# Loops of three stages written out in a line, and a tile's first comparisons moved to the end of the chunk ahead

### What is the reference?

```python
x = x + attn(cond(x, mask, idx, idx_mask, u_prev, ...), ...)
x = x + ffn(cond2(x, language_ids, ...), gate_w, weight)

def cond(x, prior_mask, prior_indices, prior_index_mask, u_prev, ...):   # B=4, S=1024, D=512, 16 heads of 32
    Q, K, V = proj(Wq, bq), proj(Wk, bk), proj(Wv, bv)
    lam = LAMBDA_MAX * exp(-ALPHA * u_prev)
    scores = einsum('bhqd,bhkd->bhqk', Q, K) * scale
    bias = lam * where(prior_mask, 0.0, -1.0)
    dense_out = einsum('bhqk,bhkd->bhqd', softmax(scores + bias), V)
    # sparse: softmax over the 32 keys named for each query (idx: 1024 x 32)
    out = where(lam >= SPARSE_THRESHOLD, sparse_out, dense_out)
    return out @ Wo.T + bo

def attn(x, ..., rel_table):
    scores = (einsum('bhid,bhjd->bhij', Q, K) + einsum('bhid,ijd->bhij', Q, rel_table[rel_pos])) / sqrt(d)
    return einsum('bhij,bhjd->bhid', softmax(scores), V) -> @ Wo.T + bo
```

### What does the change do?

All turns of the prior's stage on SyncE, ScalarE, VectorE and TensorE, and all turns of both attentions on every engine that has them, are written out by the Python loop in place of the hardware loop; so the values in their waits and addresses are constants. GpSimd's loop of the prior's stage and the loops of the other blocks stay. In the prior's stage VectorE copies a tile's named keys and makes its first `LEAD` comparisons at the end of the chunk ahead (the first two tiles': ahead of the turns), where before it did so at the beginning of the tile's own chunk. The copy then waits for an earlier count of TensorE (that of the tile before last).

```diff
@@ prior_projection_block
-        n = EACH * (g % SECOND_CHUNK)
-        first, end = (n + ahead if n else 0), n + EACH + ahead
-        return [(k, j) for j in range(min(first, NSPARSE), min(end, NSPARSE))]
+        n = EACH * (g % SECOND_CHUNK) + ahead
+        return [(k, j) for j in range(min(n, NSPARSE), min(n + EACH, NSPARSE))]
@@ on SyncE, ScalarE, VectorE and TensorE
-                with sp.Fori(0, B - 1) as b:
+                for b in range(B - 1):
                     turn(b)
                 turn(B - 1, True)
@@ VectorE
-                def keys(it, k, tile):
-
-                    dve.wait_ge(same_used, it * (2 * NSPARSE) + (NSPARSE + NSAME))
-                    dve.tensor_copy(key_t[:, k, :], key1[:, bass.ds(tile, 1), :]).then_inc(key_ready, 1)
+                def begin(tile):
+
+                    if tile >= 2:
+                        dve.wait_ge(same_used, NSPARSE * (tile - 1) + NSAME)
+                    dve.tensor_copy(key_t[:, tile % 2, :], key1[:, tile, :]).then_inc(key_ready, 1)
+                    dve.wait_ge(key_ready, tile + 1)
+                    for j in range(LEAD):
+                        compare(tile // 2, tile % 2, j)
 
                 def turn(b, last=False):
-                    keys(b, 1, b * 2 + 1)
-                    dve.wait_ge(key_ready, b * 2 + 2)
                     for g in range(GT):
                         if g == SECOND:
                             split(b, 1)
                         if g == NEXT and not last:
                             split(b + 1, 0)
-                        if g == SECOND_CHUNK and not last:
-                            keys(b, 0, b * 2 + 2)
-                            dve.wait_ge(key_ready, b * 2 + 3)
                         for k, j in counts(g, LEAD, last):
                             compare(b + (1 - k), k, j)
+                        if g % SECOND_CHUNK == SECOND_CHUNK - 1 and not last:
+                            begin(2 * b + 2 + g // SECOND_CHUNK)
...
-                dve.tensor_copy(key_t[:, 0, :], key1[:, 0, :]).then_inc(key_ready, 1)
-                dve.wait_ge(key_ready, 1)
-                for j in range(NSPARSE):
+                begin(0)
+                for j in range(LEAD, NSPARSE):
                     compare(0, 0, j)
                 dve.wait_ge(cols_loaded, 16 * 4)
                 split(0, 0)
-                with dve.Fori(0, B - 1) as b:
+                begin(1)
+                for b in range(B - 1):
                     turn(b)
                 turn(B - 1, True)
@@ prior_attention_block (SyncE, ScalarE, VectorE, TensorE) and relative_block (GpSimd as well)
-                with pe.Fori(0, B - 1) as it:
+                for it in range(B - 1):
                     for u in steps(False):
                         step(it, u)
```

More of the change, by code:

```diff
@@ L296, in _ @@
                 split(0, 0)
-                with act.Fori(0, B - 1) as b:
+                for b in range(B - 1):
                     turn(b)
@@ L458, in _ @@
                 pe.wait_ge(w_lo_done, len(stages))
-                with pe.Fori(0, B - 1) as b:
+                for b in range(B - 1):
                     turn(b)
@@ L798, in _ @@
                     tile(0, tt)
-                with sp.Fori(0, B - 1) as it:
+                for it in range(B - 1):
                     for tt in range(4, NT + 4):
@@ L844, in _ @@
                     step(0, u)
-                with act.Fori(0, B - 1) as it:
+                for it in range(B - 1):
                     for u in steps(False):
@@ L904, in _ @@
                     step(0, u)
-                with dve.Fori(0, B - 1) as it:
+                for it in range(B - 1):
                     for u in steps(False):
@@ L1211, in _ @@
                     unit(0, r)
-                with pool.Fori(0, B - 1) as it:
+                for it in range(B - 1):
                     for r in range(AHEAD, NU + AHEAD):
```

### What did one profiled run look like?

One profiled execution on the slowest core, in us unless ns is written; L12 is line 12 of the kernel. 1 busy time (PEld: TensorE's weight loads), 2 busy tenths in 40 slices (PEclk: granted clock), 3 DMA queues, 4 the chain that ended last, 5 costly groups with the idle time before them and its releaser, 6 DMA issues. The chain is left out here.

```text
span 4214.2 us, 105752 instructions
## 1 busy us (share of the span) xinstructions
PE 3810.7 (90%) x33868; PEld 2863.2 (68%) x33868; DVE 2984.8 (71%) x5619; ACT 2564.0 (61%) x4634; POOL 961.9 (23%) x1390
## 2 busy tenths in 40 slices
PE   8999799999999969996999999999999996885995
PEld 4666677777777747774666666666666665764784
DVE  6654798998999953223888788878888885776234
ACT  3343687887888842222777777777777774443231
POOL 2223000000000000002444444444444441000245
PEclk9999899999999989997999999999999998996998
DMA  4445654564646423435999999999999995433469
GB/s 165 169 169 182 170 157 128 147 158 120 158 129 157 121 92 129 137 116 166 322 325 330 326 306 319 328 312 311 322 326 332 327 327 176 135 128 116 154 218 337
DMA packets 383878, 900.44 MB, mean 214 GB/s; under 512 B 68850, under 2 KB 138226, under 8 KB 383218
## 3 DMA queue, kind: packets, MB, share of 16 engines
q1 hardware_dynamic: 309970, 593.37, 43.6%
q0 software_dynamic: 71648, 297.32, 22.6%
q10 hardware_dynamic: 1728, 3.15, 0.2%
HBM read 503.99 MB, written 389.60 MB: 212 GB/s over the span
## 5 line engine op out<-in xcount | busy, mean ns | idle before, releaser
L1392 DVE CUSTOM_DVE_ANT_0 ab_scores<-ab_scores,ab_added 128x1024 f32<-128x1024 f32 x512 | 629.8, 1230 | 266.7 <-PE ab_scores L1472 212.5
L862 DVE CUSTOM_DVE_ANT_0 aa_scores<-aa_scores,aa_added 128x1024 f32<-128x1024 f32 x512 | 629.1, 1229 | 108.1 <-PE aa_scores L925 103.8
L829 ACT ACTIVATE aa_prob<-aa_scores,aa_negmax 128x1024 f32<-128x1024 f32 x512 | 570.6, 1114 | 146.2 <-DVE aa_negmax L862 139.1
L1329 ACT ACTIVATE ab_prob<-ab_scores,ab_negmax 128x1024 f32<-128x1024 f32 x512 | 570.7, 1115 | 121.1 <-DVE ab_negmax L1392 113.2
L1452 PE MATMUL ab_bank<-ab_ident,ab_prob 128*128 128x128 f32 x4096 | 624.0, 275 | 11.2 <-DVE ab_u_sb L1379 2.2
L1452 PEld LDWEIGHTS ab_bank<-ab_ident,ab_prob 128*128 128x128 f32 x4096 | 502.2, 141 | 133.1 <-DVE ab_u_sb L1379 33.2
L1460 PE MATMUL ab_bank<-ab_r,ab_q 128*128 128x384 f32 (+2 forms) x1152 | 520.3, 461 | 78.9 <-DVE ab_r L1361 22.6
L936 PE MATMUL aa_bank<-aa_ident,aa_prob 128*128 128x128 f32 x4096 | 534.2, 274 | 0.8 <-DVE aa_probT L879 0.8
L936 PEld LDWEIGHTS aa_bank<-aa_ident,aa_prob 128*128 128x128 f32 x4096 | 480.7, 141 | 72.0 <-issue 1.8
L1177 POOL DMA_DIRECT2D ab_added<-position_scores x512 | 274.5, 536 | 712.5 <-DMA position_scores<-ab_u_sb 538.6
L925 PE MATMUL aa_scores<-aa_k,aa_q 128*128 128x512 f32 x1024 | 372.9, 445 | 43.1 <-DMA aa_ident<-in_ident 16.7
(11 more groups left out here) (272 smaller groups left out, 6379.8 us busy)
## 6 DMA issues: line engine op xcount, KB each, us to landing
position_scores<-ab_u_sb SPq DMA_DIRECT2D x512, 132.0 KB, 5.7
aa_added<-prior_bias SPq DMA_DIRECT2D x128, 512.0 KB, 3.7
ab_added<-position_scores POOLq DMA_DIRECT2D x128, 512.0 KB, 7.9
position_scores<-ab_u_sb SPq DMA_DIRECT2D x512, 116.0 KB, 4.6
ab_added<-position_scores POOLq DMA_DIRECT2D x128, 448.0 KB, 6.0
position_scores<-ab_u_sb SPq DMA_DIRECT2D x512, 100.0 KB, 4.1
ab_added<-position_scores POOLq DMA_DIRECT2D x128, 384.0 KB, 5.4
position_scores<-ab_u_sb SPq DMA_DIRECT2D x512, 84.0 KB, 3.6
```

Of the source, the lines that this page charges most:

```text
L829: act.activation(prob[u % NP][:, :], scores[u % 2][:, :], ACT.Exp, bias=negmax[:, u % 4:u % 4 + 1], scale=-1.0, accum_out=den[:, tt % 2, h ...
L862: dve.tensor_tensor_reduce(out=dst[:, :], in0=dst[:, :], in1=added[tt % NADD][:, :], scale=-SCALE, scalar=3e38, op0=ALU.add, op1=ALU.min, ...
L1329: act.activation(prob[u % NP][:, :], scores[u % 2][:, :], ACT.Exp, bias=negmax[:, u % 4:u % 4 + 1], scale=-1.0, accum_out=den[:, tt % 2, h ...
L1392: dve.tensor_tensor_reduce(out=dst[:, :], in0=dst[:, :], in1=added[u % NADD][:, :], scale=-SCALE, scalar=3e38, op0=ALU.add, op1=ALU.min, a ...
```

### How fast was the old version?

| | |
|---|---|
| median of 3 runs | 4216.19 us (4215.41 to 4219.17) |
| the profiled execution | 4216.03 us, span 4214.2 us |
| TensorE (PE) busy | 3810.7 us, 90% of the span |
| VectorE (DVE) busy | 2984.8 us, 71% |
| ScalarE (ACT) busy | 2564.0 us, 61% |
| GpSimd (POOL) busy | 961.9 us, 23% |
| mean granted TensorE clock | 0.96 of full speed |
| DMA | 900.44 MB, mean 214 GB/s |

### What was expected?

TensorE was taken to bound the prior's stage, and code gaps to lie on the attentions' path. 9 + 1 + 15.2 + 12.4 + 1 = 38.6 us off 4216.2 gave 4177.6, predicted as 4178 us, 8 times in 10 between 4168 and 4193.

### Faster or slower?

Run time went down by 1.0%.

The changed kernel took 4174.66 us (median of 4 runs, 4170.66 to 4179.22), the kernel before 4217.51 us beside it: a ratio of 0.9899, with a 95% interval of 0.9882 to 0.9916, so 43 us less (35 to 50 us). The profiled execution has a span of 4177.6 us, 36.6 us under that of before.

What follows compares the result with a forecast made beforehand.

Steps and rivals of the forecast that it cites:

- The gaps lie on the path: Both attentions: VectorE and ScalarE stood still at the same moments as TensorE, so removing TensorE's gaps shortens the kernel.
- TensorE's waits for code: Score products at two backward jumps in each attention: 15.2 us and 12.4 us, gone once the loops are written out.
- The restart term: Both attentions: the restart of the pipeline after the jumps adds perhaps 1 us in total to the gain.
- No loss from straight code: Written-out turns run at the pace of looped ones, 98 against 99 VectorE additions in 200 us: no gain or loss.
- The lesser case: Second attention: if the nearly always busy DMA engines set its pace, the 12.4 us come back only in part.
- six gaps of 1.5 us: Prior's stage, chunk starts: TensorE waits for a first comparison made too late; the change removes all six, 9 us.
- the one ahead: Prior's stage: the wait ahead of the first turn, at most 2.5 us, of which 1 us was counted as gain.
- The six comparisons ahead of an eviction: Prior's stage: comparisons of 0.57 us each, 3.4 us, stay hidden, as TensorE has four banks and a group takes 4 us.
- The jump costs nothing in the prior's stage: Prior's stage: a chunk start at a loop edge waits no more than one in mid-turn, 1.5 us each.

### Why was the prediction right, and where its terms were off?

The prediction said 4178 us (4168 to 4193), faster by 38.6 us; 4174.7 us was measured, 43 us less (35 to 50 us). The main cause is the one it named: in both attentions every jump back of a hardware loop stopped the pipeline until the code had come in anew. In the trace of the kernel before, each such stop is a wait "issue" of the score product, one that ends with nothing the profile shows. These are the rows at the second jump of the first attention:

```profile
1001.63 0.28 ACT L821 ACTIVATE aa_rT<-aa_oT 128x128 f32<-128x128 f32 x1 [5.30 <-issue]
...
1002.77 1.21 PE L925 MATMUL aa_scores<-aa_k,aa_q 128*128 128x512 f32 x2 [7.46 <-issue]
...
1004.18 1.23 DVE L862 CUSTOM_DVE_ANT_0 aa_scores<-aa_scores,aa_added 128x1024 f32<-128x1024 f32 x1 [8.20 <-PE aa_scores L925]
```

While all three stood still, between 996 and 1001 us, both queues that bring code had packets:

```profile
q8 instruction: 1, 0.02, 1.7%
q14 instruction: 2, 0.02, 1.4%
```

The number hit the forecast more closely than its terms did. By the traces the prior's stage gave 2.7 us less than its term and the first attention 1.6 us less, while the second attention gave more, between 15.6 and 19.7 us where 12.9 was counted. That these cancel was luck.

Point by point:

- **The jumps are the cause.** With the turns written out in both attentions the first took 14 us less and the second 20 us less in the profiled execution. With three loops of one pass each in place of written-out turns, so with the loops' branches but no jump back, the first attention kept its length (1061.8 us against 1061.7) and the second came out 3.1 us longer, within the scatter of traces; the kernel's median was 8 us over that of the change, 4182.4 us, and a small cost of those branches stays open. With loops of half a turn, so six jumps in place of none, the first attention got 49.8 us longer, 8.3 us a jump. Register values in the waits are not the cause: a looped turn that ends without a jump back takes 262.5 us, no more than a written-out one.
- **The gaps lie on the path: right, but not only TensorE's.** The forecast read that VectorE and ScalarE stood still at the same moments. Each of them waits for code of its own: with TensorE's loops alone written out it stood still 5.2 us for ScalarE in place of its own 7.5, and the kernel gained nothing (4218 against 4215 us). With TensorE's loops alone put back into the changed kernel it took 4222 us, with ScalarE's alone 4190 us, against 4175.
- **A jump costs more than TensorE's wait for code.** The forecast counted TensorE's waits for code, 15.2 us in the first and 12.4 us in the second attention, and one more microsecond for all four restarts, 28.6 us. In the first attention a turn with a jump took 271.3 and 272.0 us and one without 262.5: 9.1 us a jump, of which 7.6 are the wait and 1.5 the restart of a chain in which VectorE began 8.2 us late. The restart term was under-sized: 1 us for four, measured about 1.5 us for one.
- **No loss from straight code: missed by 1.3 us a turn.** The forecast expected written-out turns to run at the pace of looped ones, from 98 against 99 additions in 200 us, which can't resolve 0.5%. Turns without a jump in the first attention take 263.5 to 264.0 us where ScalarE is written out and 262.4 to 262.5 us where it is looped, whatever the other engines do. It gave back 3.6 us over three turns and so hid most of the missing restart. Why ScalarE's written-out form is slower was not tested.
- **The second attention.** The lesser case was that busy DMA engines would swallow the gain. They did not: two kernels with all loops there (the one before, and the one with only the comparisons moved) took 1536.0 and 1532.6 us, three without a jump back there 1516.3, 1519.4 and 1520.3, so 15.6 us on average, more than the 12.4 us of waits. The scatter of 2 to 4 us between kernels with the same second attention is about as large as the restart.
- **The prior's stage: 7.3 us in place of 10.** The forecast took all of six gaps of 1.5 us away, and 1 us of the one ahead. But 0.26 us of each is no wait for a comparison: a chunk start with no comparison to wait for has the same 0.26 us, before and after. That row stood in the trace of the kernel before. The wait at the first chunk fell by 0.1 us only, since there the comparisons still follow the split of the tokens. With the comparisons moved and the loops kept the six gaps summed to 3.7 us (9.1 before, 1.8 with the whole change), so moving gave 5.4 us and writing out 1.9. Why writing out gave those 1.9 us was not tested.
- **The six comparisons ahead of an eviction did stay hidden:** no gap of TensorE over 0.5 us is left at a chunk's start or end after the first.
- **The jump costs nothing in the prior's stage** was right: with the comparisons moved and the loops kept, a chunk start at a loop edge waited 0.74 us and one in mid-turn 0.57. The code queues show what differs. Between 125 and 330 us the kernel before, in its second and third passes, brought in two packets,

```profile
q8 instruction: 1, 0.02, 0.0%
q14 instruction: 1, 0.01, 0.0%
```

and the changed kernel, with the same work written out, eleven:

```profile
q8 instruction: 7, 0.11, 0.2%
q14 instruction: 4, 0.03, 0.1%
```

A pass there has 927 instructions on TensorE, 210 on VectorE and 80 on ScalarE, counted as the trace's records from one jump to the next; they were kept. The passes of the first attention have 7048, 938 and 834, and each jump had to wait for code; so did the loops of half a turn, with 3525, 471 and 418. The second projections, whose loops both kernels keep, point the same way: with 805 instructions on TensorE a pass, TensorE has no wait "issue" over 0.2 us there.

```profile
PE pb_bank L642 <- issue: 1.0, 4, 0.2
```

That the body's size is the reason is read from these counts and was not tested by making a stage's body larger; where the body begins and ends in the blocks of code was not varied either. The Trainium skill, "Runtime: NRT & Kernel Launch", section "Instruction fetch mechanics", says that code is refilled in blocks of 16 KiB (256 instructions), in sequence, the next while the current one runs, and that a taken branch to a target outside the two blocks held must fetch it first. The trace agrees in the size of a packet of the first queue (4.34 MB in 265 packets, 16.4 KB each) and in the stop at a jump; the packets of the second queue are half as large (1.56 MB in 191, 8.2 KB each), and for them the measurement decides. The same section puts the store of TensorE at 2048 instructions and of most others at 512. TensorE's bodies of 927 and 805 instructions lie under that and were kept, those of 3525 and 7048 lie over it and were not. ScalarE's body of 418 lies under 512 and was not kept either, with 6.2 us at each jump, so a body smaller than the store is not safe by that alone.

### What carries over to other kernels?

In this kernel a wait "issue" of several microseconds that occurred as often as a loop jumped back was a wait for code. Look for such waits on every engine that the loop holds in step: the gaps lie side by side, so writing out TensorE alone gained nothing (4218 against 4215 us), looping TensorE alone lost all (4222 us), and looping ScalarE alone lost 16 of the 43 us (4190 us). The gain comes in full only when all of them are written out. A loop whose passes bring in no code packets has little to give by being written out (1.9 us in the prior's stage). A gap is worth only what is left when its wait ends earlier: look for the same gap at a place where that wait doesn't occur.

### What did the runs show that was not expected?

- A jump's gap hardly depends on the body: 7.6 us for TensorE with 7048 instructions, 7.2 us with 3525; for ScalarE 5.2 us with 834 and 6.2 us with 418.
- VectorE had a gap of 6.4 us for its own code that no row of the kernel before showed, as TensorE's later product was named in its place; it came to light only with TensorE written out.
- The first attention's turn ran 1.3 us faster with ScalarE looped, with register values in its waits, than with ScalarE written out with constants (262.4 against 263.7 us). The cause is open.
